# Local attention of a two-layer transformer kernel: queries padded to 128 rows per head, work spread anew over the slots of a tile

**Profile.** The page is one execution under the profiler, slowest core; times in us unless marked ns, Lnnn a source line. Parts: engine busy times, 40 slices in busy tenths (PEclk is TensorE's granted clock), DMA queues, the critical chain, the costliest instruction groups (busy, mean ns, idle before and its releaser), DMA issues.

```text
span 3968.9 us, 54114 instructions; the slowest of 8 cores (3911.8 to 3968.9 us)
## 1 busy us (share of the span) xinstructions
PE 3194.7 (80%) x19805; PEld 1598.5 (40%) x19805; DVE 1603.1 (40%) x2763; ACT 1069.8 (27%) x2239; POOL 776.0 (20%) x780
## 2 busy tenths in 40 slices
PE   5899999747888865999998778884999994876774
PEld 2344444314444532444443344542444452333442
DVE  3334443225456643223221446663222223455543
ACT  1222222114344530011110335441111110334443
POOL 1023332343223220000000322221000002222322
PEclk9879999668788867999999788875999997888886
DMA  8112221151112129301111412115811106722110
GB/s 140 63 48 86 80 80 64 64 104 42 46 49 59 54 44 184 92 22 48 64 43 41 79 45 58 49 50 120 135 54 54 48 33 141 185 75 72 57 45 33
DMA packets 133367, 282.84 MB, mean 71 GB/s; under 512 B 17614, under 2 KB 64094, under 8 KB 133106
## 3 DMA queue, kind: packets, MB, share of 16 engines
q1 hardware_dynamic: 70162, 206.62, 15.4%
q0 software_dynamic: 62944, 72.75, 12.9%
HBM read 265.96 MB, written 81.79 MB: 88 GB/s over the span
## 4 chain that ended last, share of the span: by engine, by line
PE 63%; DVE 13%; issue 7%; DMA 7%; POOL 6%; ACT 4%; DVEq 0%; SPq 0%; another core or an unknown queue 0%; POOLq 0%; ACTq 0%
PE PS_P L1234 9%; PE PS_G L1218 9%; PE PS_A L1218 8%; PE PMB L1107 5%; PE PM L918 4%; PE PM L903 3%; PE PSB L1069 3%; DMA hs<-y_d 2%; PE PSC L981 2%; POOL rs L598 2%; PE PSB L1072 2%; PE PMB L1132 2%; DVE bn_e L2082 2%; PE PM_e L1418 2%; PE POT L969 2%
## 5 line engine op out<-in xcount | busy, mean ns | idle before, releaser
L1218 PE MATMUL PS_G<-hT,w 128*128 128x512 bf16 (+3 forms) x1760 | 400.2, 372 | 34.8 <-DVE pT L2059 32.1
L1652 ACT ACTIVATE gelu<-PS_G,b1g_c 128x512 f32<-128x512 f32 (+1 forms) x220 | 144.1, 655 | 940.8 <-PE PS_A L1218 885.6
L1218 PE MATMUL PS_A<-hT,w 128*128 128x512 bf16 (+3 forms) x1760 | 393.5, 367 | 0.0
L1234 PE MATMUL PS_P<-w,pT 128*128 128x512 bf16 x1628 | 374.0, 381 | 9.0 <-DMA w<-w_ffn_w 9.0
L1069 PE MATMUL PSB<-kTb,qTb 64*128 64x128 bf16 (+2 forms) x1048 | 241.4, 275 | 153.7 <-ACT Pb L1570 120.4
L1570 ACT ACTIVATE Pb<-PSB,low 128x640 bf16<-128x640 f32 x296 | 235.0, 794 | 445.6 <-DVE low L1909 422.5
L2059 DVE SCALAR_TENSOR_TENSOR pT<-PS_A,b1a_c,gelu 128x512 bf16<-128x512 f32 (+1 forms) x220 | 155.8, 710 | 484.2 <-ACT gelu L1652 484.0
L1107 PE MATMUL PMB<-wb,hTb 128*128 128x512 bf16 x1000 | 300.1, 454 | 52.5 <-DMA wb<-w_ffn_qkv 26.6
L1218 PEld LDWEIGHTS PS_G<-hT,w 128*128 128x128 bf16 (+1 forms) x1760 | 172.5, 100 | 219.4 <-issue 53.2
L1218 PEld LDWEIGHTS PS_A<-hT,w 128*128 128x128 bf16 (+1 forms) x1760 | 174.4, 99 | 185.1 <-issue 10.0
L1234 PEld LDWEIGHTS PS_P<-w,pT 128*128 128x128 bf16 x1628 | 153.5, 98 | 223.5 <-issue 58.7
(11 more groups left out here) (201 smaller groups left out, 5093.3 us busy)
## 6 DMA issues: line engine op xcount, KB each, us to landing
w<-w_ffn_w POOLq DMA_DIRECT2D x20, 1024.0 KB, 57.4
y_d<-xres SPq DMA_DIRECT2D x37, 512.0 KB, 2.9
res<-y_d SPq DMA_DIRECT2D x37, 512.0 KB, 6.2
hs<-y_d SPq DMA_DIRECT2D x73, 256.0 KB, 6.9
xa<-xin SPq DMA_DIRECT2D x32, 512.0 KB, 5.3
xr<-xin SPq DMA_DIRECT2D x24, 512.0 KB, 4.5
x_d<-xr SPq DMA_DIRECT2D x24, 512.0 KB, 2.6
xln_d<-xl SPq DMA_DIRECT2D x24, 512.0 KB, 3.0
```

The source lines that it names most:

```text
L1218: mm = e.matmul(out[0:wd, k, 0:cols], p.w1[:, d, c0:c0 + wd], hT[:, d, :], start=(d == 0), stop=(d == 7))
L1234: e.matmul(out, p.pT[0:wd, cc, ti * TIL:(ti + 1) * TIL], p.w2[0:wd, cc, cols2], start=(cc == 0), stop=False)
L1652: e.activation(p.gelu[0:wd, k, 0:cols], p.PS_G[0:wd, k, 0:cols], AF.Gelu, bias=p.b1g_c[0:wd, cc:cc + 1], scale=1.0).then_inc(*S["act_gate" ...
```

**Old kernel.**

| what | value |
|---|---|
| time, 3 runs | 3966.66 us median (3951.48 to 4013.18) |
| the profiled execution's own time | 3970.44 us |
| its span, slowest core (core 7) | 3968.9 us |
| spans of the eight cores | 3911.8 to 3968.9 us |
| granted TensorE clock, core by core | 0.853 to 0.866 of full speed |
| PE busy | 3194.7 us, 80% of the span |
| DVE busy | 1603.1 us, 40% |
| ACT busy | 1069.8 us, 27% |
| POOL busy | 776.0 us, 20% |
| first and last row maximum in the two local stages | 914.9 and 2709.8 us |

**Task.**

```
for l in range(2):
    h = shift_token(x); q, k, v = split(h @ wqkv[l])          # 1024 -> 3 x 512, 8 heads of 64
    q = l2norm(q) * qs; k = l2norm(k) * ksc                    # per head
    q = q*cos*scale + rotate_half(q)*sin*scale
    k = k*cos/scale + rotate_half(k)*sin/scale
    sim  = (q * 8) @ k.T over the own and the last window; masked where i < j or i > j + 512 or j == -1
    attn = softmax(sim); o = attn @ v
    x = x + o @ wo[l]
    ... feed-forward with GELU gate, untouched here
```

**Modification.** Five things are done, all in the stages of local attention.

- `qTb` grows from `[128, 2, 4, 128]` to `[128, 2, 8, 128]`: each head has a block of its own, its 64 values in the rows where the head's keys lie and zeros (written once) in the other 64. A score product reads 128 rows of both; the keys' other 64 rows are those of the neighbouring head, against zeros. DVE copies the transposed queries in two copies of 64 rows.
- The four full masks have a buffer each and are loaded at the start of the stage.
- A projection (8 products into one PSUM bank) is done in two halves, in slots 0 to 5 instead of 0 to 2; the output projection goes from slots 3 and 4 to 6 and 7, and the transposes and copies that hang on them move with them.
- DVE takes the row maximum of head n + 1 at the end of slot n, instead of that of head n at its start. Normalising and rotating of the rows of a tile also move: sum of squares in slot 6, the product with the inverse norm in slot 0 of the next tile, then slots 1 and 3.
- The cosine product of the queries is done by POOL instead of DVE, and DVE copies the probabilities of four heads of eight, where it copied five.

```diff
-        self.qTb = E(nc.sbuf_tensor("qTb", [TIL, 2, 4, TIL], BF16))
+        self.qTb = E(nc.sbuf_tensor("qTb", [TIL, 2, 8, TIL], BF16))
-        self.mask_s = E(nc.sbuf_tensor("mask_s", [TIL, 2, 640], BF16))
+        self.mask_s = E(nc.sbuf_tensor("mask_s", [TIL, 4, 640], BF16))
-ON_VECTOR = (1, 2, 3, 5, 7)
+ON_VECTOR = (2, 4, 5, 7)
 # POOL
-    for j in (15, 16):
-        load_mask(j)
+    for k in range(4):
+        e.dma_start(out=p.mask_s[:, k, :], in_=p.mask_sp_d[k]).then_inc(*S["mask_in0"].up16(("L", l)))
+        if h0 == 0:        # in rotate(i), after the sine products
+            e.tensor_tensor(p.ra[:, 0:8, :], p.raw[:, i % 2, 0:8, :],
+                            p.tabs[:, i % 2, 0, :].unsqueeze(1).broadcast_to([TIL, 8, 64]), op=ALU.mult
+                            ).then_inc(*P.up(("L", l, i, "rot")))
-        if j in (16, 17):
-            load_mask(j + 1)
 # PE
-            mm = e.matmul(p.PSB[:, n % 2, po:po + wd], p.qTb[o:o + 64, j % 2, q, :], p.kTb[o:o + 64, q, ro:ro + wd],
+            mm = e.matmul(p.PSB[:, n % 2, po:po + wd], p.qTb[:, j % 2, h, :], p.kTb[:, h // 2, ro:ro + wd],
-        project_bank(S["act_evicted"].at(("L", l, i, "qkv"[part])))
-        for d in range(8):
+        if half == 0:
+            project_bank(S["act_evicted"].at(("L", l, i, "qkv"[part])))
+        for d in range(4 * half, 4 * half + 4):
...
-            if made(l, j + 2) and s < 3:
-                part = (0, 1, 2)[s]
-                if part or j + 2 >= Q_LO[l]:
-                    project(j + 2, part)
-            if j - 1 >= Q_LO[l] and s in (3, 4):
-                project_out(j - 1, s - 3)
+            if made(l, j + 2) and s < 6 and (s > 1 or j + 2 >= Q_LO[l]):
+                project(j + 2, s // 2, s % 2)
+            if j - 1 >= Q_LO[l] and s >= 6:
+                project_out(j - 1, s - 6)
-            if j - 1 >= Q_LO[l] and s == 2:
+            if j - 1 >= Q_LO[l] and s == 3:
                 out_transposes(j - 1)
-            if made(l, j + 1) and s in (3, 4):
+            if made(l, j + 1) and s in (4, 5):
 # ACT
+            if made(l, j + 2) and (s in (4, 6) or s == 2 and j + 2 >= Q_LO[l]):
+                project_copy(j + 2, s // 2 - 1)
+            if made(l, j + 3) and s == 7:
+                row_copy(j + 3)
             if head_of(l, n):
                 exponent(n)
-            if made(l, j + 2) and s < 3:
-                ...
-            if made(l, j + 3) and s == 6:
-                row_copy(j + 3)
 # DVE
-            e.tensor_copy(p.qTb[:, i % 2, :, :], src).then_inc(*V.up(("L", l, i, "qT")))
+            for par in range(2):
+                r = slice(64 * par, 64 * par + 64)
+                e.tensor_copy(p.qTb[r, i % 2, :, :].rearrange("p (a b) c -> p a b c", b=2)[:, :, par, :], src[r, :, :]
+                              ).then_inc(*V.up(("L", l, i, "qT")))
-            if head_of(l, n):
-                peak(n)
+            if s == 0 and j - 2 >= Q_LO[l]:
+                out_rows(j - 2, 1)
+            if s == 7 and Q_LO[l] <= j - 1 < NT:
+                out_rows(j - 1, 0)
+            if s == 2 and Q_LO[l] <= j - 1 < NT:
+                out_scale(j - 1)
+            if made(l, j + 1):
+                if s == 0:
+                    unit_rows(j + 1)
+                elif s == 1:
+                    scaled(j + 1)
+                elif s == 3:
+                    rotated(j + 1)
+                elif s == 5 or s == 4 and j + 1 >= Q_LO[l]:
+                    side_copy(j + 1, s - 4)
+            if head_of(l, n + 1):
+                peak(n + 1)
             if head_of(l, n - 1) and s in ON_VECTOR:
                 prob_copy(n - 1)
+            if made(l, j + 2) and s == 6:
+                norms(j + 2)
```

More of the change, by code:

```diff
@@ L306, in key_runs @@
         if 15 <= j <= 18:
-            runs.append([off, r, TIL, p.mask_s[:, j % 2, off:off + TIL]])
+            runs.append([off, r, TIL, p.mask_s[:, j - 15, off:off + TIL]])
         elif t in (0, 4):
@@ L558, in load_rows @@
                     ).then_inc(*S["xb_in%d" % (i % 3)].up16(("L", l, i)))
[L560 to L564, removed]
     for i in range(KV_LO[l], KV_LO[l] + 3):
@@ L1063, in scores @@
         if 15 <= j <= 18:
-            w.wait_ge(*S["mask_in%d" % (j % 2)].at(("L", l, j)))
+            w.wait_ge(*S["mask_in0"].at(("L", l)))
         else:
             w.wait_ge(*S["cast_in"].at(("mask", l)))
-        q, o = h // 2, (h % 2) * 64
         for po, ro, wd, mask in key_runs(p, j):
-            mm = e.matmul(p.PSB[:, n % 2, po:po + wd], p.qTb[o:o + 64, j % 2, q, :], p.kTb[o:o + 64, q, ro:ro + wd],
+            mm = e.matmul(p.PSB[:, n % 2, po:po + wd], p.qTb[:, j % 2, h, :], p.kTb[:, h // 2, ro:ro + wd],
                           start=True, stop=mask is None)
@@ L1099, in row_transposes, with project @@
         mm.then_inc(*S["xposed"].up(("L", l, i, "h")))
-    def project(i, part):
+    def project(i, part, half):
         w.wait_ge(*S["act_evicted"].at(("L", l, i, "hT")))
         w.wait_ge(*S["qkv_in%d" % part].at(("L", l)))
-        project_bank(S["act_evicted"].at(("L", l, i, "qkv"[part])))
-        for d in range(8):
+        if half == 0:
+            project_bank(S["act_evicted"].at(("L", l, i, "qkv"[part])))
+        for d in range(4 * half, 4 * half + 4):
             sh = 1 if d < 4 else 0
@@ L1108, in project @@
                           start=(d == 0), stop=(d == 7))
-        mm.then_inc(*S["projected"].up(("L", l, i, part)))
+        if half:
+            mm.then_inc(*S["projected"].up(("L", l, i, part)))
     def side_transposes(i, side):
@@ L1139, in pe_local @@
                 scores(n + 1)
-            if made(l, j + 2) and s < 3:
-                part = (0, 1, 2)[s]
-                if part or j + 2 >= Q_LO[l]:
-                    project(j + 2, part)
-            if j - 1 >= Q_LO[l] and s in (3, 4):
-                project_out(j - 1, s - 3)
+            if made(l, j + 2) and s < 6 and (s > 1 or j + 2 >= Q_LO[l]):
+                project(j + 2, s // 2, s % 2)
+            if j - 1 >= Q_LO[l] and s >= 6:
+                project_out(j - 1, s - 6)
             if head_of(l, n - 1):
                 prob_transposes(n - 1)
-            if j - 1 >= Q_LO[l] and s == 2:
+            if j - 1 >= Q_LO[l] and s == 3:
                 out_transposes(j - 1)
-            if made(l, j + 1) and s in (3, 4):
-                if s == 4 or j + 1 >= Q_LO[l]:
-                    side_transposes(j + 1, s - 3)
+            if made(l, j + 1) and s in (4, 5):
+                if s == 5 or j + 1 >= Q_LO[l]:
+                    side_transposes(j + 1, s - 4)
             if made(l, j + 3) and s == 6:
@@ L1166, in transpose_banks @@
                 bank[("P", n - 1)] = len(bank) % 2
-            if j - 1 >= Q_LO[l] and s == 2:
+            if j - 1 >= Q_LO[l] and s == 3:
                 bank[("o", j - 1)] = len(bank) % 2
-            if made(l, j + 1) and s == 3 and j + 1 >= Q_LO[l]:
+            if made(l, j + 1) and s == 4 and j + 1 >= Q_LO[l]:
                 bank[("q", j + 1)] = len(bank) % 2
-            if made(l, j + 1) and s == 4:
+            if made(l, j + 1) and s == 5:
                 bank[("k", j + 1)] = len(bank) % 2
@@ L1623, in act_local @@
             n = 8 * j + s
+            if made(l, j + 2) and (s in (4, 6) or s == 2 and j + 2 >= Q_LO[l]):
+                project_copy(j + 2, s // 2 - 1)
+            if made(l, j + 3) and s == 7:
+                row_copy(j + 3)
             if head_of(l, n):
                 exponent(n)
-            if made(l, j + 2) and s < 3:
-                part = (0, 1, 2)[s]
-                if part or j + 2 >= Q_LO[l]:
-                    project_copy(j + 2, part)
             if head_of(l, n - 1) and s not in ON_VECTOR:
                 prob_copy(n - 1)
-            if j - 1 >= Q_LO[l] and s == 2:
+            if j - 1 >= Q_LO[l] and s == 4:
                 out_copy(j - 1)
-            if made(l, j + 2) and s == 3:
+            if made(l, j + 2) and s == 5:
                 squares(j + 2)
-            if made(l, j + 3) and s == 6:
-                row_copy(j + 3)
 def act_ffn(p, e, w, l):
@@ L1952, in scaled @@
     def scaled(i):
-        h0 = first_head(l, i)
         w.wait_ge(*S["pool"].at(("L", l, i, "tab")))
         w.wait_ge(*V.now())
[L1956 to L1959, removed]
+        e.tensor_tensor(p.ra[:, 8:16, :], p.raw[:, i % 2, 8:16, :],
+                        p.tabs[:, i % 2, 2, :].unsqueeze(1).broadcast_to([TIL, 8, 64]), op=ALU.mult
+                        ).then_inc(*V.up(("L", l, i, "scaled")))
     def rotated(i):
@@ L1983, in dve_local @@
     e.memset(p.hTb[:, KV_LO[l] % 2, :, 0:1], 0.0).then_inc(*V.up(("L", l, "zeroed")))
+    for par in range(2):
+        e.memset(p.qTb[64 * par:64 * par + 64, :, :, :].rearrange("p k (a b) c -> p k a b c", b=2)[:, :, :, 1 - par, :],
+                 0.0).then_inc(*V.up(None))
     w.wait_ge(*S["const_in"].at(("L", l)))
-    for j in range(KV_LO[l] - 3, NT + 1):
+    for j in range(KV_LO[l] - 3, NT + 2):
         for s in range(8):
```

(16 more changed lines are left out.)

**Outcome.** Faster: a run takes 6.6% less time than it did.

The changed kernel takes 3687.50 us in the median (3682.73 to 3696.86, 4 runs). The kernel before, run beside it, took 3951.48 to 4029.89 us; the ratio of the two is 0.934, with a 95% interval of 0.9308 to 0.9373, so it is faster by 6.6%. The ratio leaves out executions in which the chip was disturbed, so it is not the quotient of the medians. Windows and waits are those of core 7 where no other core is named; the spans and busy times in the table are of each kernel's slowest core.

A forecast was written before the change was run, and what follows sets the result against it. PE's work, together with the waits in its order, was taken to bound local attention. Usual tiles 185 us plus fully masked tiles 50 us gave 235 us, less 10 us for new bank waits: 3740 us, range 3670 to 3835.

The forecast's parts named there:

- the tile time of about 21 us: Local attention: a usual tile falls from 25.98 us to about 21 us, 5 us less in each of 37 tiles, 185 us.
- The padding: Score products in local attention: 128 rows throughout shrink PE's own work, 2.5 us less for a usual tile.
- the price: Scores of one head: about 0.38 us to the next transpose instead of 0.69 us, with 128 rows throughout.
- the step from it to the tile: Usual tiles: 0.3 us less for a head was taken as 2.5 us less for a tile.
- The waits: PE's idle time in usual tiles: maxima a slot ahead and projections in halves take about half of 5.15 us, 2.5 us.
- the granted clock of 0.87: Usual tile of local attention: the granted clock at which the forecast read the engines' busy times.
- The fully masked tiles: Tiles of up to 37.82 us lose 30.0 us of mask waits and some 20 us of further row-count changes.
- The 20 us for changes of row count: Fully masked tiles: further row-count changes vanish, some 20 us more after the wider products are paid.
- The new waits for the bank of the projections: Output projection and its single bank: new waits between them, 10 us taken off the gain.
- The rival: POOL, one product more, delivers late; PE waits 5 us or more per tile for transposes: 3970 us; within 2%: 0.07.
- DVE as the next floor: Usual tile: DVE keeps nearly 17.46 us of work, less about 1 us, and is the next floor; tile about 21 us.

**Why the prediction was right, and which of its terms were not.**

The kernel became faster by 6.6% (ratio 0.934, 0.9308 to 0.9373), 3687.5 us against 3740 forecast with a range of 3670 to 3835. Direction, range and the tile time of about 21 us came out, but two of the terms of the sum were wrong and stood in for each other.

**The main cause is the new order of work over a tile's slots.** Before, PE stood still for 2.4 to 2.7 us in one stretch of each of four usual tiles, while DVE did a residual add and a sum of squares ahead of the row maximum that the next scores hung on. Behind that it ran at half clock (1.2 GHz) for 7 us in one tile and some 10 in three others. With the new order PE's longest wait in four usual tiles is 1.0 us. With the whole change but 64-row products the kernel took 3713.28 us, ratio 0.9401 (0.9351 to 0.9451), and a usual tile fell from 26.5 to 21.0 us. PE's work is the same there as before the change, so its time in a tile splits into 3.2 us less busy time by the clock (granted 0.82 before, 1.00 there) and 2.3 us less idle time; no run changed the clock without the gaps. That kernel also had the four mask buffers, which usual tiles do not use, the cosine product on POOL, worth some 0.6 us in a tile (21.8 us with it back on DVE, 21.2 without), and one copy of probabilities fewer on DVE, whose worth was not measured alone.

**Within the order, the projections in halves are the largest part of those tried.** Made whole again in slots 0 to 2 of the changed kernel, which leaves slots 3 to 5 without such work, they cost 3.5% (ratio 0.9667), with a tile of 24.9 us, gaps of 1.9 us in slots 4 and 5 and the clock back at 0.88. The maxima a slot ahead are worth 1.3% when taken from the changed kernel (ratio 0.9458) and 0.4% when added to the kernel before (ratio 0.9958): the two runs fit a head start that pays once PE has work in every slot. The new places of DVE's other operations and of the output projection were not undone alone, as they hang on when the projections are copied out; how much is theirs stays open.

**The padding: the price was right, the step from it to the tile failed.** The forecast read 0.69 us for the scores of a head with 64-row products and expected 0.38 with queries padded to 128 rows; it is 0.38. It then took the 0.3 us as saved in each head, 2.5 us for a usual tile. Padding alone gave 0.8 us (26.5 to 25.7) and 1.7% in all (ratio 0.9826). In the changed kernel it gives nothing in usual tiles, 21.0 us without and 21.3 with it, and 3 us in those with a mask on all five key blocks. PE's spared time turned into waiting: for the exponential PE waited 120 us before and 187.6 us with the padding alone. The forecast's step that what PE is spared comes off the tile failed there: waits for other engines, and not PE's sum of work alone, set the tile. The Trainium skill, "TensorEngine Tiling (Array Packing)", section "Key Properties", says that changing the tiling mode drains the engine; the rows fit that, with 0.14 us from a 64-row product to the 128-row one behind it against 0.06 us between two of 128 rows.

**The waits: the term was half of what the order gave.** For the maxima a slot ahead and the projections in halves the forecast took half of 5.15 us of idle time, 2.5 us. Without the padding the idle time did fall by about that, 2.3 us; but the forecast held the granted clock of 0.87 as given, and the clock was low behind the gap and rose with the new order. The 3.2 us of half clock were the missing term; that they are near the 2.5 us wrongly put down to padding was luck. The Trainium skill, "TensorE: Matmul & The Clock Gate", section "HAM oscillation — how this bites in real kernels", describes a loop that waits in each pass and starts each pass cold; this trace agrees in the main, with a clock of 1.00 up to the gap and some 1.4 us beyond it, 0.52 over the 7 us behind that and 1.00 again.

**The fully masked tiles** were to give 50 us beyond a usual tile's gain, 30 of them by mask loads. The loads' waits did vanish (30.0 us to none), and tiles of up to 38.2 us came down to 21.2, as fast as the others, which is 58 us more than a usual tile's gain in the seven tiles counted. The 20 us for changes of row count came out too: without the padding these tiles took 24.2 us at most, 19 us more over seven. With it their additional mask products cost nothing that shows. The last two tiles of each stage, 16 us less together, were not in the sum at all.

**The new waits for the bank of the projections** were put at 10 us, for the output projection. Its waits there grew by 26 us, from 22.1 to 47.9, and those of the other projections, for which nothing was put down, by 72 us, from 11.7 to 83.2. They are idle time of PE; what they cost in time was not tried.

**The rival**, GpSimd late with one product more and PE waiting 5 us a tile, did not come: DVE waits only 0.24 us for the inverse norms in a typical tile, and with the product back on DVE the kernel was not faster (ratio 0.9376, tiles of 21.8 us instead of 21.2). **DVE as the next floor** was half right: 21 us is the tile, but DVE is busy for only 16.2 of them, as is PE, and ACT for 13.6. Most of the waits that are left lie at the one bank that all projections share, 131 us in both stages (83.2 and 47.9). That this bank is the next limit was not tried.

These lines say who waited for the operations on that bank (us, times), in the kernel before:

```profile
  PE PMB L1132: 22.1, 28
...
  PE PMB L1107: 11.7, 13
```

And in the changed kernel, L1103 being the projections and L1129 the output projection:

```profile
  PE PMB L1103: 83.2, 108
...
  PE PMB L1129: 47.9, 65
```

**What to carry to other kernels.**

Where PE runs in program order beside slower engines, cut its independent work in pieces and put one in each slot: even filling removed a gap of 2.6 us in each tile and, behind it, half-clock time that came to 3.2 us. Read the granted clock stretch by stretch within one period of the loop; a low mean can be the shadow of a single wait, as here, and then it is a term of the sum and not a constant. Before putting down a saving on the busiest engine as time, ask what it waits for next: here 3.6 us of busy time spared in a tile gave 0.8 us.

**What the runs showed of the hardware.**

- The half clock followed gaps far shorter than a tile. In the kernel before it came behind 2.65 us of idle, and some 1.4 us after PE had gone on (1228.55, clock 0.91 from 1229.5 to 1230.0 and 0.50 behind it). With the projections made whole again it came within the second of two gaps of 1.91 and 1.85 us, with only a few transposes, attends and scores between them. In the kernel before with the maxima a slot ahead, it came behind gaps of 1.51 and 1.01 us. Four usual tiles of the changed kernel without the padding, where PE never waited over 0.5 us, ran at 1.00 throughout; in four of the changed kernel, with waits of up to 1.0 us, it held for some 3 us once.
- Score and mask products of equal row count follow each other in 0.05 to 0.06 us at 128 columns; with the row count changing at each one they take 0.14 to 0.17 us.
- DVE's add of the two rotated halves (128 x 1024, f32 in, bf16 out) took 1.23 us with POOL idle, and 1.72 us where a product of POOL (0.75 us) reached 0.63 us into it; with 0.43 us of overlap it took 1.53, with 0.24 us 1.34. The Trainium skill, "SBUF — State Buffer", section "SBUF: two separate sides", has the two engines share a pair of ports that one holds for a whole instruction; the longer row fits that.
